# Early expert tiles as plain loads from rows put in expert order during attention; row and list entry of a column sent together at the end of a turn

## The chip, the cores and the metric

One core of one Trainium2 chip. The metric is the device time of the kernel in microseconds, median of several executions.

## The reference, cut to what matters

A transformer layer over 32 sequences of 274 tokens (1 class token, 196 image patches, 77 text tokens), width 192, so 8768 tokens: patch embedding, causal attention with 12 heads of 16, then a mixture of experts.

```
h = concat(tok(x), txt)                      # [32, 274, 192]
h = h + attn(layernorm(h))                   # 12 heads, rope, causal
g = layernorm(h)
route_c = argmax(softmax(g @ Wsc)); dropped = rank by probability within the expert >= N / 4
route_u = argmax(softmax(g @ Wsu))
out = h + ffn(g, common expert route_c) + dropped * ffn(g, unique expert route_u)
ffn(x) = gelu(x @ W1 + b1) @ W2 + b2         # 192 -> 768 -> 192, 4 common and 4 unique experts
```

## The kernel before, in words

The program has two blocks with a barrier between them. Each engine has its own list of instructions and takes them strictly in order; SP issues the plain transfers, POOL the indirect ones.

**Attention block** (`attention`). It runs in turns: turn t brings sequence t in and carries older ones through later steps (a lag in turns stands beside each step's name in the tables STEADY and ROUNDS). In one turn PE does the embedding of sequence t, the products of QKV, three rounds of scores for row maxima (M0, M1, M2; one DVE reduction each, L843), three rounds of scores for the exponentials (S0, S1, S2; L461), and so on. The rounds share one set of four PSUM banks, so PE may not start S1 before DVE has read M1. In program order DVE does per turn: the output row `h` (L950), the statistics, the normalised row `xn2` (L856, which waits for POOL's `rstd`, L721), the second half of the embedding (L987), statistics (L847, L852), the reduction of M1 (L843). POOL masks the probabilities (`causal`, L728), makes the inverse roots (L719, L721), and at the end of three turns in four (turns 12 to 14, 16 to 18, ..., 36 to 38) sends list entries for three columns of 128 tokens: `send_ids` (L122), an indirect transfer of 8 bytes a token to its place in `list_d`, which is in expert order. For that DVE has ranked the tokens (`position`). The rows themselves (448 numbers: the normalised row laid out for the products, and `h`) go by plain transfers to `rows_d`, in token order (L320, L323). Every fourth turn (t = 9, 13, ...) also deals with the last 18 tokens of four sequences (tails).

**Experts block** (`experts`). Tiles of 256 tokens of one expert; 44 tiles are worked on here, 40 in straight code, then a loop over groups of four. Per tile SP loads the weights `W` (1443 KB, buffers of four tiles) and the tile's list `L`; POOL gathers the 256 rows by the numbers of the list (`gather`, L1280 and L1283, two indirect transfers), and writes the result rows to the output by the same numbers (`send`, L1291 and L1310, two indirect transfers). PE does `up(t)`, the transposes of the rows of tile t+1 (`turn`), `down(t-1)`. ACT and DVE split W into a high and a low part, half by half (L1438, L1536), before `up` can use it. DVE finishes a tile with L1546 and L1555; the semaphore `y_ready` then says that W and X of the tile are free. In tiles 0 to 8 DVE and PE also search the thresholds of dropping (tests, L1560 to L1568); in tiles 9 to 12 ties, drops and the lists of unique experts follow; in tiles 13 to 30 POOL sends four columns of the unique list per tile (L122). From tile 35 on a tile adds to rows of the output that it fetches first (`fetch`, `base_rows`).

SP's order in the experts block for a tile t from the fourth on:

```
load_list(t)
wait_apart(sp, y_ready, t.n - (DEPTH - 1))
load_w(t)
```

and POOL's: gather(t), the column sends of tiles 13 to 30, send(t-3).

Of the kernel before, what the change touches and what calls it, by code (L numbers as in the profile page):

```python
# [33 lines left out]
NX = 4  # L34
# [16 lines left out]
RC = DX + D  # L51
NOWHERE = 2.0 ** 14
# [46 lines left out]
class Routed:  # L99


    def __init__(self, sb):
# [14 lines left out]
        self.cnt = sb("cnt", [P, NX])  # L117

# [7 lines left out]
def attention(nc, A, K, rows_d, list_d, out):  # L126

    ctx = ExitStack()
    with ctx:
# [65 lines left out]
        nobody = sb("nobody", [P, RN * 2 // P])  # L195
        mx = sb("mx", [P, UNIT, 2])
# [36 lines left out]
        listed = sem("listed")  # L233

# [23 lines left out]


        @block.sync  # L260
        def _(sp):
# [9 lines left out]

            for t in map(Turn, range(TURNS)):
                if t.t == 0:
# [430 lines left out]
        def _(pool):  # L704
            for x in (rr, rrt, nm, *ht, *QKT):
                pool.memset(x[:], 0.0).then_inc(zeroed, 1)
            pool.wait_ge(zeroed, 10)
# [32 lines left out]
            for t in map(Turn, range(TURNS)):  # L740
# [40 lines left out]
                u, part = divmod(t.t - 12, 4)  # L781
                if 0 <= u < NG - 1 and part < 3:
                    if part == 0:
                        pool.wait_ge(pos_ready, u + 1)
                    if t.t == 12:
# [3 lines left out]
            pool.wait_ge(listed, 16 * UNIT * (NG - 1))  # L789


        @block.vector
        def _(dve):
# [148 lines left out]

            for t in map(Turn, range(TURNS)):
# [110 lines left out]
                if t.tail[12] is not None:  # L1054
                    position(t.tail[12])
                if t.tail[0] is not None:
# [10 lines left out]
class Tile:  # L1067
# [19 lines left out]

    def based(self):

        return self.at_least(FIXED)  # L1090
# [10 lines left out]
SPREAD, PER_TILE = SEARCH + 4, 4  # L1101
assert SEARCH * TESTS >= 27 and SPREAD + COLS // PER_TILE < FIXED - 3 and COLS % PER_TILE == 0
# [17 lines left out]
def experts(nc, A, K, rows_d, list_d, out):  # L1120

    ctx = ExitStack()
    with ctx:
# [29 lines left out]
        counts = sb("counts", [P, 2 * NX])  # L1153
        more = sb("more", [P, 2 * NX, KTH])
        nt = sb("nt", [P, 2 * NX])
        skip = sb("skip", [P, 2 * NX])
        first = sb("first", [P, 2 * NX])
        past = sb("past", [P, TILES, 2 * NX - 1])
        moved = sb("moved", [P, TILES, 2 * NX - 1])
        tex = sb("tex", [P, TILES])  # L1160
        wrow = sb("wrow", [P, TILES], U32)
        lrow = sb("lrow", [P, TILES], U32)
# [8 lines left out]
        X = [sb(f"X{i}", [P, 2, RC]) for i in range(DEPTH)]  # L1171
# [22 lines left out]
        x_in = sems("rows_in")  # L1194
# [35 lines left out]
        def _(sp):  # L1230
# [3 lines left out]

            def load_list(t):
                if t.at_least(DEPTH):

                    wait_apart(sp, list_in[t.i], t.quad * 16)
# [3 lines left out]
            def body(t):  # L1242
                if t.number == 0:
                    sp.wait_ge(placed, 1)
                    for i in range(DEPTH):
                        load_w(Tile(0, i))
                    sp.wait_ge(listed, 16 * UNIT)
                    for i in range(DEPTH):
                        load_list(Tile(0, i))
                if t.at_least(DEPTH):  # L1250
                    if t.number == FIXED:
# [3 lines left out]
                    load_list(t)  # L1255
# [7 lines left out]
        def _(pool):  # L1263
            for c in range(COLS - UNIT, COLS):
                send_ids(pool, K, list_d, 0, c, listed)
            for x in (*X, *base):
                pool.memset(x[:], 0.0).then_inc(cleared, 1)
            pool.wait_ge(cleared, 2 * DEPTH)
# [3 lines left out]

            def gather(t):

                wait_apart(pool, list_in[t.i], t.quad * 16 + 16)
                if t.at_least(2):
                    wait_apart(pool, x_in[(t.i - 2) % DEPTH], t.before(2).quad * 32 + 32)
                if t.at_least(DEPTH):
# [470 lines left out]
```

## Time and profile before

| | |
|---|---|
| median of 3 executions | 1564.82 us (1561.38 to 1564.93) |
| the profiled execution, its own time | 1560.94 us |
| its span | 1559.2 us |
| PE busy | 1276.5 us (82%) |
| DVE busy | 791.0 us (51%) |
| ACT busy | 557.2 us (36%) |
| POOL busy | 692.4 us (44%) |
| mean granted TensorE clock | 0.908 |
| moved by DMA | 142.57 MB |

The span reaches from the first to the last instruction; the execution's own time is 1.7 us more. Attention fills the span up to about 979 us, the experts block begins at 987 us. Busy time of POOL includes the time in which it makes the descriptors of an indirect transfer (about 1 us each). A granted clock of 1.0 is 2.4 GHz and one of 0.5 is 1.2 GHz.

### The profile page before, as it was taken

What the parts mean: (1) busy time and instruction counts of PE and PEld (TensorE: products, weight loads), DVE (VectorE), ACT (ScalarE), POOL (GpSimd) and SP (SyncE); (2) the same over time, 40 slices, a digit from 0 to 9 for tenths busy, and PEclk for the clock granted to TensorE, in tenths of its full rate; (3) what the DMA queues carried; (4) which work ended last, traced back from release to release, by engine and by line L of the source; (5) the groups of instructions that cost most, each with busy time, mean ns of one, the idle gap of its engine ahead of it and who ended that gap; (6) DMA issues with size and microseconds to landing.
All of it is one profiled execution on the core that took longest, in us unless ns stands there. A gap on an engine that the chain in (4) does not pass through costs nothing. (4 is left out here: it accounts for less than half of the span.)

```text
span 1559.2 us, 33675 instructions
## 1 busy us (share of the span) xinstructions
PE 1276.5 (82%) x13104; PEld 1086.9 (70%) x13104; DVE 791.0 (51%) x1851; ACT 557.2 (36%) x958; POOL 692.4 (44%) x1037
## 2 busy tenths in 40 slices
PE   1589999999999999999999975059967768789554
PEld 1467777778778777777777764059867768789554
DVE  2354656565575666565665643239863333334231
ACT  0123344434334343434344441025433333345231
POOL 2123334233534434443444343425547777765453
PEclk7699999999999999999999996569998888899788
DMA  3201111111312212122212011536654555566430
GB/s 107 71 18 48 42 62 47 46 62 40 72 35 55 57 53 59 37 72 38 70 38 48 25 41 39 102 98 220 226 182 141 163 191 167 168 222 213 142 122 18
DMA packets 69187, 142.57 MB, mean 91 GB/s; under 512 B 20711, under 2 KB 53462, under 8 KB 63399
## 3 DMA queue, kind: packets, MB, share of 16 engines
q1 hardware_dynamic: 53702, 113.42, 24.1%
q0 software_dynamic: 15328, 27.00, 5.9%
q8 instruction: 106, 1.74, 0.5%
q14 instruction: 51, 0.41, 0.1%
HBM read 111.86 MB, written 31.87 MB: 92 GB/s over the span
## 5 line engine op out<-in xcount | busy, mean ns | idle before, releaser
L728 POOL TENSOR_SCALAR_AFFINE_SELECT PT<-PT 128x512 f32<-128x512 f32 x192 | 117.3, 634 | 300.4 <-ACT PT L617 300.4
L617 ACT ACTIVATE PT<-round_banks 128x1752 f32<-128x1752 f32 x96 | 156.6, 1631 | 169.2 <-PE round_banks L461 169.2
L1379 PE MATMUL y_ps<-W,Gl 128*128 128x192 f32 x1056 | 204.1, 355 | 2.3 <-issue 2.3
L843 DVE TENSOR_REDUCE nm<-round_banks 128x12 f32<-128x1536 f32 x96 | 168.6, 1757 | 66.6 <-PE round_banks L434 63.8
L1379 PEld LDWEIGHTS y_ps<-W,Gl 128*128 128x128 f32 x1056 | 195.0, 213 | 2.6 <-issue 2.6
L1458 ACT ACTIVATE Gl<-h_ps,W 128x256 f32<-128x256 f32 x264 | 115.8, 474 | 182.0 <-PE h_ps L1369 169.9
L122 POOL DMA_INDIRECT list_d<-meta,pos x144 | 147.5, 1024 | 65.6 <-issue 39.9
L1350 PE MATMUL xt_ps<-ident,X 128*128 128x128 f32 x88 | 28.6, 343 | 151.5 <-DMA X<-rows_d,gid 151.4
L1369 PE MATMUL h_ps<-XH,Wh 128*128 128x256 f32 x528 | 148.3, 298 | 3.5 <-DVE XH L1529 3.3
L378 PE MATMUL gen<-w_emb,xT 128*128 128x192 f32 (+1 forms) x768 | 142.4, 337 | 7.6 <-DMA ident<-in_ident_dram 7.6
L1369 PE MATMUL h_ps<-XH,Wl 128*128 128x256 f32 x528 | 140.6, 287 | 0.0
L378 PEld LDWEIGHTS gen<-w_emb,xT 128*128 128x128 f32 (+1 forms) x768 | 119.0, 171 | 15.6 <-DMA ident<-in_ident_dram 7.6
L1350 PEld LDWEIGHTS xt_ps<-ident,X 128*128 128x128 f32 x88 | 15.1, 172 | 156.2 <-DMA X<-rows_d,gid 135.1
L1310 POOL DMA_INDIRECT out_dram<-Y,sid x88 | 93.5, 1062 | 66.2 <-POOL sid L1291 28.7
L461 PEld LDWEIGHTS round_banks<-QKT 32*128 32x128 f32 x2304 | 94.2, 186 | 38.1 <-DVE nm L843 18.5
L1283 POOL DMA_INDIRECT X<-rows_d,gid x88 | 98.1, 1115 | 50.3 <-POOL gid L1280 35.9
L1536 DVE TENSOR_TENSOR Wl<-W,Wh 128x768 fp32r<-128x768 f32 x88 | 84.3, 959 | 70.4 <-ACT Wh L1438 67.4
L461 PE MATMUL round_banks<-QKT 32*128 32x146 f32 (+2 forms) x2304 | 108.6, 316 | 4.6 <-DVE nm L843 2.8
L1369 PEld LDWEIGHTS h_ps<-XH,Wh 128*128 128x128 f32 x528 | 103.8, 197 | 4.3 <-issue 4.3
L1369 PEld LDWEIGHTS h_ps<-XH,Wl 128*128 128x128 f32 x528 | 103.7, 196 | 0.0
L737 POOL TENSOR_TENSOR rr<-ropeA,ropeB 128x384 f32<-128x384 f32 x64 | 66.1, 1034 | 83.0 <-DVE ropeB L878 82.9
L434 PE MATMUL round_banks<-QKT 32*128 32x256 f32 (+1 forms) x1536 | 92.4, 356 | 0.0
(233 smaller groups left out, 2482.9 us busy)
## 6 DMA issues: line engine op xcount, KB each, us to landing
W<-in_experts_dram SPq DMA_DIRECT2D x44, 1443.0 KB, 7.0
xT<-in_xT_dram SPq DMA_DIRECT2D x32, 591.0 KB, 4.1
rows_d<-xn SPq DMA_DIRECT2D x32, 256.0 KB, 3.4
rows_d<-h SPq DMA_DIRECT2D x32, 192.0 KB, 3.7
out_dram<-h SPq DMA_DIRECT2D x32, 192.0 KB, 5.7
QKT<-mT SPq DMA_DIRECT2D x192, 2.0 KB
list_d<-meta,pos POOLq DMA_INDIRECT x144, 5.8
h<-in_txt_dram SPq DMA_DIRECT2D x32, 44.2 KB
```

The lines of the kernel that those rows point to most:

```text
L122: pool.indirect_dma_start(list_d[:, :], bass.IndirectOffsetOnAxis(K.pos[:, kind, c:c + 1], 0), K.meta[:, kind, c, :], None, bounds_check=2 ...
L378: mm = pe.matmul(g[0:m, 0:D], xT[b % 2][:, c, cols], w_emb[:, c, :], start=(c == 0), stop=(c == EC - 1))
L434: mm = pe.matmul(R[:, i, at:at + (k + 1) * P], q[rows, j, tok(k)], q[rows, JG + j, 0:(k + 1) * P], start=False, stop=True, skip_group_chec ...
L461: mm = pe.matmul(R[:, i, at:at + n], q[rows, JG + j, klo:klo + P], q[rows, j, qlo:qlo + n], start=True, stop=True, skip_group_check=True)
L617: act.activation(PT[(JG * b + j) % 2][:], R[:, :, 0:438], ACT.Exp, scale=SCALE).then_inc(exps, 1)
L728: pool.affine_select(x[:, :, at:at + P], x[:, :, at:at + P], [[0, GH], [1, P]], ALU.is_ge, 0.0, base=0, channel_multiplier=-1)
L843: dve.tensor_reduce(nm[:, 12 * j:12 * j + 12].rearrange("p (h r) -> p h r", r=3), R[:, :, 0:3 * P].rearrange("p h (r k) -> p h r k", k=P), ...
L1283: pool.indirect_dma_start(X[t.i][:, k, :], None, all_rows, bass.IndirectOffsetOnAxis(gid[t.par][:, k:k + 1], 0), bounds_check=N - 1, oob_i ...
L1310: pool.indirect_dma_start(out_rows, bass.IndirectOffsetOnAxis(sid[t.i][:, k:k + 1], 0), Y[t.i][:, k, :], None, bounds_check=N - 1, oob_is_ ...
L1369: mm = pe.matmul(h_ps[f % 3][:, 0:ROWS], w[t.par][:, cols], x, start=(k == 0), stop=(k == len(products) - 1))
L1379: mm = pe.matmul(y_ps[t.par][:, k * D:(k + 1) * D], Gl[t.par][:, f, k * P:(k + 1) * P], W[t.i][:, W2O + f * D:W2O + (f + 1) * D], start=(f ...
L1458: act.activation(Gl[t.par][:, f, :], h_ps[f % 3][:, 0:ROWS], ACT.Gelu, bias=W[t.i][:, B1O + f:B1O + f + 1]).then_inc(g_ready, 1)
```

## The change

A second table in DRAM, `sorted_d`, holds rows in expert order: 450 numbers, the 448 of `rows_d`, the scale, and the token's number. The first 26 tiles (EARLY) take whole tiles of tokens of the first 28 sequences from it.

- SP, one turn ahead, loads three columns of rows from `rows_d` to a buffer `stage` in SBUF (two halves).
- POOL, at the end of the same 21 turns as before, copies scale and number into the three rows of each lane (two small copies), waits for them, and sends for each of the three columns the row (1800 bytes a token, indirect, to `sorted_d`) and then the list entry: six indirect transfers in place of three.
- DVE works out which expert and rows the first 26 tiles have at turn 37 (`early_tiles`, some 14 small operations).
- In the experts block tiles 0 to 25 have no list and no gather. SP loads X of the tile with one plain transfer of 461 KB, as soon as the block begins for tiles 0 to 3, and from tile 4 on after the result rows of tile t-4 have landed (`y_out`), since their numbers lie in X. That load stands ahead of the load of W(t) on SP. POOL only sends: its order is now send(t-3), then the column sends, five a tile in tiles 13 to 25 and two a tile from 26 on.
- From tile 26 on tiles work as before, but the copy of the numbers for a tile's gather and send is made a step earlier, and gathers of tiles 26 to 29 also wait for `y_out` of tile t-4.

```
+def send_row(pool, K, sorted_d, row, c, sent):
+    pool.indirect_dma_start(sorted_d[:, :], bass.IndirectOffsetOnAxis(K.pos[:, 0, c:c + 1], 0), row,
+                            None, bounds_check=NX * RN - 1, oob_is_err=False).then_inc(sent, 16)
...
@@ attention, SP @@
+            def load_stage(n):
+                u, part = divmod(n, GROUP)
+                half = n % 2
+                if n >= 2:
+                    sp.wait_ge(sorted_out[half], 16 * GROUP * (n // 2))
...
+                for k in range(GROUP):
+                    at = GROUP * part + k
+                    if at < UNIT - 1:
+                        sp.dma_start(stage[:, half, k, 0:RC],
+                                     rows_d[4 * u + at // 2, at % 2 * P:(at % 2 + 1) * P, :]).then_inc(staged[half], 16)
...
             for t in map(Turn, range(TURNS)):
+                n = staging(t.t + 1)
+                if n is not None:
+                    load_stage(n)
@@ attention, POOL @@
-                    for c in range(u * UNIT + 3 * part, u * UNIT + 3 * part + 3):
-                        send_ids(pool, K, list_d, 0, c, listed)
+                    pool.tensor_copy(stage[:, half, :, RC], K.meta[:, 0, cs, 0]).then_inc(ready, 1)
+                    pool.tensor_copy(stage[:].bitcast(U32)[:, half, :, RC + 1], C["ids"][:, cs]).then_inc(ready, 1)
+                    pool.wait_ge(staged[half], staged_by(n))
+                    pool.wait_ge(ready, 2 * n + 2)
+                    for k in range(GROUP):
+                        send_row(pool, K, sorted_d, stage[:, half, k, :], GROUP * n + k, sorted_out[half])
+                        send_ids(pool, K, list_d, 0, GROUP * n + k, listed)
@@ experts, SP @@
+            def load_sorted(t):
+                if t.number >= DEPTH:
+                    sp.wait_ge(y_out[t.i], t.quad * 32)
+                row = sp.value_load(lrow[0:1, bass.ds(t.n, 1)], min_val=0, max_val=NX * RN - ROWS)
+                sp.dma_start(X[t.i][:], sorted_d[bass.ds(row, ROWS), :].rearrange("(p k) c -> p k c", k=2)).then_inc(sorted_in[t.i], 16)
...
-                    load_list(t)
+                    if t.sorted():
+                        load_sorted(t)
+                    else:
+                        load_list(t)
                     wait_apart(sp, y_ready, t.n - (DEPTH - 1))
                     load_w(t)
@@ experts, POOL @@
+                wait_apart(pool, y_ready, t.n - (DEPTH - 1))
+                if t.number is not None and t.number < EARLY + DEPTH:
+                    pool.wait_ge(y_out[t.i], t.quad * 32)
...
             def body(t):
-                gather(t)
+                if not t.sorted():
+                    gather(t)
```

How it moves instructions. **POOL at the end of a turn** (before, then changed; `UsbT` and `rstd` are the next turn's first work):

```order
L729 AFFINE_SELECT PT<-PT 128x4x18
L122 DMA list_d<-meta,pos 77824x2 x3
L748 COPY UsbT<-Usb 128x3x18
L719 TENSOR_SCALAR veps<-mv 128x2
L721 TENSOR_TENSOR rstd<-veps,minus_half 128x2
```

```order
L810 AFFINE_SELECT PT<-PT 128x4x18
L873 COPY stage<-meta 128x3
L874 CAST stage<-route_consts 128x3
L166 DMA sorted_d<-stage,pos 38912x450
L160 DMA list_d<-meta,pos 77824x2
L166 DMA sorted_d<-stage,pos 38912x450
L160 DMA list_d<-meta,pos 77824x2
L166 DMA sorted_d<-stage,pos 38912x450
L160 DMA list_d<-meta,pos 77824x2
L829 COPY UsbT<-Usb 128x3x18
L800 TENSOR_SCALAR veps<-mv 128x2
```

Two copies and three transfers more stand ahead of `UsbT` and `rstd`.

**SP in the experts block**, one tile (before, then changed; TENSOR_LOAD reads a row number into a register):

```order
L1239 TENSOR_LOAD lrow
L1239 ISA x2
L1240 ISA
L1240 DMA L<-list_d 128x4
L1232 TENSOR_LOAD wrow
L1232 ISA x2
L1233 ISA
L1233 DMA W<-in_experts_dram 128x2886
```

```order
L1354 TENSOR_LOAD lrow
L1354 ISA x2
L1355 ISA
L1355 DMA X<-sorted_d 128x900
L1347 TENSOR_LOAD wrow
L1347 ISA x2
L1348 ISA
L1348 DMA W<-in_experts_dram 128x2886
```

The load of X has the place of the load of the list, ahead of W.

**POOL in tiles 13 to 25**, one tile (before, then changed):

```order
L122 DMA list_d<-meta,pos 77824x2 x4
L1291 CAST sid<-L 128x2
L1310 DMA out_dram<-Y,sid 8768x192 x2
L1280 CAST gid<-L 128x2
L1283 DMA X<-rows_d,gid 128x448 x2
```

```order
L1445 DMA out_dram<-Y,X 8768x192 x2
L160 DMA list_d<-meta,pos 77824x2 x5
```

The gather and both casts are gone, and one more column send is there.

## Rows read from the trace of the kernel before

**Rows 1.** The page, part 2: PE's busy tenths in 40 slices of 39 us
```profile
PE   1589999999999999999999975059967768789554
```

**Rows 2.** Busy time by stretch, experts part: columns PE, PEld, DVE, ACT, POOL, clock, DMA
```profile
1054.00:1128.00 74.00, 72.56 (x515) 68.54 (x515) 66.69 (x189) 36.73 (x74) 39.87 (x48) 1.00 0.71 230
...
1180.00:1325.50 145.50, 110.36 (x698) 108.62 (x697) 49.06 (x84) 54.75 (x109) 105.20 (x118) 0.86 0.53 175
...
1325.50:1430.20 104.70, 86.82 (x581) 85.47 (x581) 40.75 (x70) 45.40 (x91) 70.11 (x81) 0.90 0.63 207
```

**Rows 3.** Timeline, POOL at a turn's end (start, us, what, idle before)
```profile
611.32 0.97 POOL L122 DMA_INDIRECT list_d<-meta,pos  x1 [0.30 <-issue]
...
612.28 0.25 POOL L748 COPY UsbT<-Usb 128x54 f32<-128x54 f32 x1
```

**Rows 4.** Timeline, POOL, a tile's send
```profile
1063.41 1.03 POOL L1310 DMA_INDIRECT out_dram<-Y,sid  x1 [0.83 <-POOL sid L1291]
```

**Rows 5.** The waits from 1000 us on: total, times, longest
```profile
PE xt_ps L1350 <- DMA X<-rows_d,gid: 151.4, 17, 49.2
```

**Rows 6.** Timeline, SP's queue, ACT and DVE, tiles without column sends
```profile
1389.13 0.34 SPq L1233 DMA_DIRECT2D W<-in_experts_dram  x1
...
1397.19 0.34 SPq L1233 DMA_DIRECT2D W<-in_experts_dram  x1
...
1405.79 0.83 ACT L1438 ACTIVATE Wh<-W 128x768 fp32r<-128x768 f32 x1
...
1411.63 0.56 DVE L1546 TENSOR_TENSOR Yb<-y_ps,W 128x384 f32<-128x384 f32 x1 [1.49 <-PE y_ps L1379]
```

**Rows 7.** Timeline, DVE and PE in the same turn
```profile
613.67 1.11 DVE L856 TENSOR_SCALAR xn<-h,mv,rstd 128x128 f32<-128x128 f32 x4 [0.22 <-POOL rstd L721]
...
616.60 0.35 DVE L987 TENSOR_TENSOR h<-gen,base 69x192 f32<-69x192 f32 x1 [1.82 <-PE gen L378]
...
617.93 1.76 DVE L843 TENSOR_REDUCE nm<-round_banks 128x12 f32<-128x1536 f32 x1 [0.17 <-PE round_banks L434]
...
619.94 1.12 PE L461 MATMUL round_banks<-QKT 32*128 32x274 f32 x24
```

**Rows 8.** Timeline, POOL, the turn after a group's first sends
```profile
584.92 0.23 POOL L748 COPY UsbT<-Usb 128x54 f32<-128x54 f32 x1 [0.52 <-ACT Usb L621]
```

**Rows 9.** Timeline of PE, and the stretch 909 to 916 us
```profile
911.75 2.03 PE L461 MATMUL round_banks<-QKT 32*128 32x274 f32 x24 [1.86 <-DVE nm L843]
...
909.00:916.00 7.00, 4.86 (x49) 3.77 (x42) 2.88 (x5) 1.63 (x1) 1.00 (x3) 0.51 0.36 67
```

**Rows 10.** Timeline, DVE where the pipeline drains
```profile
945.97 1.11 DVE L856 TENSOR_SCALAR xn<-h,mv,rstd 128x128 f32<-128x128 f32 x4 [5.37 <-POOL rstd L721]
```

**Rows 11.** Timeline, DVE, SP's queue, ACT and PE where the experts begin
```profile
987.39 0.16 DVE L1503 TENSOR_TENSOR counts<-cnt,route_consts 128x4 f32<-128x4 f32 x1 [8.09 <-PEq L129]
...
991.31 4.76 SPq L1233 DMA_DIRECT2D W<-in_experts_dram  x4
...
1006.28 1.58 ACT L1438 ACTIVATE Wh<-W 128x768 fp32r<-128x768 f32 x2 [32.51 <-DMA W<-in_experts_dram]
...
1029.47 0.55 PE L1369 MATMUL h_ps<-XH,Wh 128*128 128x256 f32 x1 [1.68 <-DVE XH L1529]
```

**Rows 12.** The chain that ended last: start, us, what (landings)
```profile
1461.04 5.93 DMA out_dram<-Y,sid
...
1469.42 2.69 DMA base_rows<-out_dram,sid
```

**Rows 13.** DMA issues: count, KB each, us to landing
```profile
out_dram<-Y,sid POOLq DMA_INDIRECT x88, 3.9
...
W<-in_experts_dram SPq DMA_DIRECT2D x44, 1443.0 KB, 7.0
```

**Rows 14.** Timeline, ACT and DVE, tiles with the search
```profile
1071.99 0.83 ACT L1438 ACTIVATE Wh<-W 128x768 fp32r<-128x768 f32 x1
...
1079.64 0.75 DVE L1555 SCALAR_TENSOR_TENSOR Y<-Yb,L,X 128x192 f32<-128x192 f32 x2
```

More of the change, by code:

```diff
@@ L51 @@
 RC = DX + D
+RW = RC + 2
+GROUP = 3
+EARLY = -(-(N - N // NG - NX * (ROWS - 1)) // ROWS)
 NOWHERE = 2.0 ** 14
@@ L257, in stored, with staging, staged_by @@
             return 48 * (b // 2 + 1)
+        def staging(t):
+            u, part = divmod(t - 12, 4)
+            return GROUP * u + part if 0 <= u < NG - 1 and part < GROUP else None
+        def staged_by(n):
+            return sum(16 * (GROUP if m % GROUP < GROUP - 1 else GROUP + 3) for m in range(n % 2, n + 1, 2))
         @block.sync
@@ L1055, in _ @@
                     position(t.tail[12])
+                if t.t == 4 * (NG - 2) + 13:
+                    early_tiles()
                 if t.tail[0] is not None:
@@ L1086, in at_least, with sorted, gathers, lists @@
         return self.number is None or self.number >= n
+    def sorted(self):
+        return self.number is not None and self.number < EARLY
+    def gathers(self):
+        return (self.quad - len(range(self.i, EARLY, DEPTH))) * 32 + 32
+    def lists(self):
+        return (self.quad - len(range(self.i, EARLY, DEPTH))) * 16 + 16
     def based(self):
@@ L1100 @@
 TIES, DROPS, PLACE = SEARCH, SEARCH + 1, SEARCH + 2
-SPREAD, PER_TILE = SEARCH + 4, 4
-assert SEARCH * TESTS >= 27 and SPREAD + COLS // PER_TILE < FIXED - 3 and COLS % PER_TILE == 0
+SPREAD = SEARCH + 4
+BEFORE = [sum(5 if n < EARLY else 2 for n in range(SPREAD, t)) for t in range(FIXED - 3)]
+assert SEARCH * TESTS >= 27 and BEFORE[-1] >= COLS
 def tiles(eng, body, load_last, finish):
@@ L1117, in tiles, with experts @@
     finish(Tile(last, DEPTH - 1, since))
-def experts(nc, A, K, rows_d, list_d, out):
+def experts(nc, A, K, rows_d, sorted_d, list_d, out):
     ctx = ExitStack()
@@ L1152, in experts @@
         drop = sb("drop", [P, COLS])
[L1153 to L1162, printed above, removed]
+        wrow, lrow, counts, first = K.wrow, K.lrow, K.counts, K.first
+        past = sb("late_past", [P, TILES - EARLY, 2 * NX - 1])
+        moved = sb("late_moved", [P, TILES - EARLY, 2 * NX - 1])
+        tex = sb("late_tex", [P, TILES - EARLY])
         last_quad = sb("last_quad", [1, 2], U32)
@@ L1170, in experts @@
         W = [sb(f"W{i}", [P, WCOLS]) for i in range(DEPTH)]
-        X = [sb(f"X{i}", [P, 2, RC]) for i in range(DEPTH)]
+        X = [sb(f"X{i}", [P, 2, RW]) for i in range(DEPTH)]
         base = [sb(f"base_rows{i}", [P, 2, D]) for i in range(DEPTH)]
@@ L1326, in body @@
                         fetch(t.before(2))
+                if t.number is not None and t.number < STATIC - 1:
+                    if t.number >= EARLY - 1:
+                        pick(t.next())
+                    if EARLY <= t.before(2).n < FIXED:
+                        number(t.before(2))
+                if t.number is not None and SPREAD <= t.number < FIXED - 4:
+                    if t.number == SPREAD:
+                        pool.wait_ge(placed, 2)
+                    for c in range(min(BEFORE[t.number], COLS), min(BEFORE[t.number + 1], COLS)):
+                        send_ids(pool, K, list_d, 1, c, spread_out)
                 if t.number == STATIC - 1:
@@ L1668, in build @@
         rows_d = nc.dram_tensor("rows_d", [B, S, RC], F32).ap()
+        sorted_d = nc.dram_tensor("sorted_d", [NX * RN, RW], F32).ap()
         list_d = nc.dram_tensor("list_d", [2 * NX * RN, 2], F32).ap()
-        attention(nc, A, K, rows_d, list_d, out)
-        experts(nc, A, K, rows_d, list_d, out)
+        attention(nc, A, K, rows_d, sorted_d, list_d, out)
+        experts(nc, A, K, rows_d, sorted_d, list_d, out)
     return nc
```

158 lines of the change are left out of this document (108 added, 50 removed).

## The prediction, on record before the changed kernel was run

> **What bounds the kernel now.** I read the slices first: in the attention block PE is at nine tenths or more from the third slice on [rows 1], so whatever makes PE wait there is added to the time. Then the experts block by stretches [rows 2]. ACT has nine instructions a tile, so the first stretch holds eight tiles (0 to 8, with the search): 74.0 / 8 = 9.25 us each, DVE busy 66.7 of 74. The second holds twelve (tiles 12 to 24): 12.1 us each, with POOL the engine that never rests: its four column sends of 0.97 + 0.30 us [rows 3], two sends and two gathers of about 1.03 + 0.30 and two casts with a wait of 0.83 [rows 4] fill a tile, and PE waits for the gathered rows, 151 us in the block, 49 of them before the first tile [rows 5]. The third holds ten tiles in 104.7 us, half with column sends and half at the pace of two loads of W, 8.06 us [rows 6].
>
> **Attention: POOL at the end of a turn.** Added are two copies (as the copy of 0.25 us [rows 3]), a wait for them (0.83 [rows 4]) and three indirect transfers, the nearest row for which is the send of 1.03 with 0.30 before it [rows 3, 4]: 0.45 + 0.83 + 3 x 1.33 = 5.25 us. Behind them in POOL's list is the `rstd` for which DVE's L856 already waits 0.22 us [rows 7], so nothing covers them there. From then on DVE has 1.82 + 0.17 us of slack before it must reduce M1 [rows 7]; the reduction ends 5.25 - 2.0 = 3.25 us later, and PE's S1, which follows its end by 0.25 us [rows 7] and shares the banks, starts that much later. In the turn after a group's first sends POOL has 0.52 us in hand and a little more behind it [rows 8]; I take 2.5 us. Turns 13 to 31 hold 15 such turns in five groups of three: 5 x (2.5 + 3.25 + 3.25) = **45 us**. PE has nothing to give it back with [rows 1].
>
> **The clock.** After a wait of 1.86 us PE's 24 products of L461 took 2.03 us, against 1.12 in a full turn, and the granted clock of the 7 us from 909 us was 0.51 [rows 7, 9]: it was at the lower level, 1.2 GHz, nearly throughout. The waits that I forecast are longer and come two or three times in four turns. In such 7 us PE does what takes 3.8 us at the upper level (by 2.03 against 1.12), so a fall costs up to 3.2 us. I count 2.8 us for the ten longer waits and none for the five shorter: **28 us**. The Trainium skill says the same of a kernel whose waits recur (TensorE: Matmul & The Clock Gate, HAM oscillation): each of its longer waits throttles PE anew. By a reading in which waits of 3 us leave the clock alone, the sum would be 28 us less; that is rival 1.
>
> **The drain.** In the last turns DVE waits for POOL's `rstd` outright, 5.37 us [rows 10]; the turns 33, 34 and 35 follow sends, and I take 4.1 (some slack is left in the first) + 5.2 + 5.2 = **14.5 us**. The last three turns' sends then stand one behind the other on POOL after the last-but-one ranking: 3 x 5.25 = 15.75 us, so the next block begins 16 us later than 987.4 [rows 11] by this alone; it waits for POOL, so `early_tiles` on DVE (some 14 small operations, 4 us) is hidden behind these sends, and would cost up to 4 us without them.
>
> **The first tile.** Before, W was issued 3.9 us into the block, tile 0's landed 15.0 us later, and the first product began at 1029.47 [rows 11], since lists and gathers followed. Now X and W are issued at 1.1 us intervals from the start. The block begins at 1003.1, W(0) is issued by 1005.0, and lands 15 to 20 us later (33% more bytes are in flight); with 16.5 us and 3.3 us for the splits (twice the 1.58 of a pair [rows 11], an estimate) the first product is at 1024.8 on the same scale: **-4.5 us**, the 15.75 paid for.
>
> **Tiles 4 to 25: a new loop.** The load of X(n+4) waits for the landing of tile n's result rows, and W(n+4) stands behind it on SP. Steps from the end of DVE's L1555 on tile n, y(n): POOL's two sends 0.3 + 1.33 = 1.65 to the start of the second [rows 4]; its landing, 3.9 in the middle of all and 5.93 in the loaded tail [rows 12, 13], taken as 4.7; SP 0.75 and 1.1 for X's and W's issue (the former from Y's end to row 1397.19); W's landing, 7.0 in the middle [rows 13], with X beside it and at most 8.6 as 1397.19 to 1405.79 went without a wait [rows 6], taken as 7.8. Sum 16.0, where before it was 0.75 + 7.8. Then ACT splits W(n+4), at 1405.79 in the old trace, and in the same round DVE finishes tile n+2: L1546 at 1411.63 after a wait of 1.49, Y 1.4 later [rows 6], so 7.3 us, 5.8 without that wait. So y(n+2) follows y(n) by 16.0 + 5.8 = 21.8 us, **10.9 us a tile**. With the search's operations in DVE's list it is 1079.64 + 0.75 - 1071.99 = 8.4 instead of 5.8 [rows 14]: 24.4 us, 12.2 a tile. POOL's own sum with five column sends, 2.65 + 5 x 1.28 = 9.05 us, lies below both, so the relief on POOL is not what sets the pace.
>
> Tiles 0 to 8: 4 x 24.4 - 74.0 = **+23.6 us**. Tiles 8 to 12 (ties and drops, one long wait for DVE): no change. Tiles 12 to 24: 6 x 21.8 - 145.5 = **-14.7 us**. Tiles 24 to 34: W goes out at `y_ready` again; four tiles with gathers that wait for landings and two column sends, about 9.9 us of POOL each, and six at 8.1: 88, **-17 us**. From tile 35 nothing changes. The memsets of X that are gone ran while W loaded; they cost and give nothing.
>
> On the landing of the sends the rows and the Trainium skill differ (DMA: Bandwidth & Descriptors, Anatomy of one DMA): its fit, 2.0 us plus bytes over 436 GB/s, gives an estimate of 2.2 us for one send of 96 KB, and with it the loop would be 2.5 us shorter per pair of tiles, the sum some 25 us less. The rows were taken under this kernel's load, so I go by them; the short landing is rival 3.
>
> **Sum.** 45 + 28 + 14.5 - 4.5 + 23.6 - 14.7 - 17 = +75 us on the profiled execution's 1561: 1636. That execution lies 3.9 us under the median of the runs, so the forecast is **1640 us**, slower; its own range is 1615 to 1668.
>
> **Rivals.**
> 1. *The clock holds* through waits of 3 us: 47 us instead of 75, 1612 us. For it: what the trace shows is one place only, and PE had been waiting off and on before it. Against: that one wait was shorter than those forecast [rows 9]. Chance 0.18.
> 2. *Both costs at their upper ends*: the clock falls in all 15 turns, at 3.4 us (+23), sends land in 5.9 us (+1.2 per pair of tiles, ten pairs, +12) and W in 8.6 (+8): 1683 us. Likewise if SP, which in one turn of four waits for sends of the turn just past, brings a turn's other loads late. Chance 0.17.
> 3. *The landing is short*: at 2.7 us, as a fetch of the same size took [rows 12], and W 7.0, a pair takes 2.8 us less: -28, 1612 us. Chance 0.10.
> 4. *POOL's relief pays in full*, the other side: tiles 12 to 24 at POOL's 9.05 us give -37 instead of -14.7 and the search tiles stay at 9.25, so the block gains 58 with the first tile. It decides if y(n) to W(n+4) takes 12.3 us or less, and wins only if a turn with sends grows by less than (58 - 14.5) / 15 = 2.9 us, clock included. At 1 us a turn it gives 1565 - 58 + 29.5 = 1536 us. For it speaks that POOL is what sets 12.1 us now [rows 2, 5]; against it the 0.22 us for which `rstd` is already late [rows 7]. Chance 0.12.
>
> That the change doesn't do what it says is ruled out by the order of the instructions: 26 plain loads of X, 63 row sends. The forecast keeps 0.43.
>
> **Numbers.** The range reaches from 1572 (most of rival 4 left out) to 1692 (past rival 2). A measurement of this kernel can tell about 0.3% from no change, 5 us. Faster by more: rival 4 but for a little, 0.11. Within: 0.03. Slower: 0.86.
>
> **What would show it.** In the new trace: `rstd` some 5 us later after the end of causal(., 2) in turns 13 to 15, 17 to 19 and so on, DVE's L856 waiting for it, and PE's S1 waiting about 3 us for the reduction; turns of 29 us and more in place of 26, and a clock under 1.0 in the attention stretches. Experts begin near 1090 us (987 + 45 + 28 + 14.5 + 16). ACT's first half of W waiting for its DMA in tiles 4 to 25, tiles of 11 us there and 12 in the search, SP waiting for `out_dram`. I am wrong if attention grows by less than 40 us, if POOL is without rest in tiles 13 to 25, or if those tiles take 9 us.

## The result, and the profile after

| | before | changed |
|---|---|---|
| median of 8 executions | 1562.42 us (1555.94 to 1564.93) | 1617.31 us (1611.61 to 1621.32) |
| profiled execution, its span | 1559.2 us | 1615.6 us |
| mean granted TensorE clock | 0.908 | 0.902 |
| POOL busy | 692.4 us | 684.9 us |
| moved by DMA | 142.57 MB | 170.14 MB |

The changed kernel is **slower**: ratio 1.0354, 95% interval 1.0331 to 1.0377. The forecast was 1640 us; the time lies in its own range, near the lower end.

The page of the changed kernel: part 1, then PE and the clock in 40 slices of 40 us, then two DMA rows (count, KB, us to landing).

```profile
PE 1295.0 (80%) x13104; PEld 1100.8 (68%) x13104; DVE 800.9 (50%) x1874; ACT 556.7 (34%) x958; POOL 684.9 (42%) x1035
...
PE   1689999998998998998898876316878787699554
...
PEclk7799999999999999999999987558898988899877
...
W<-in_experts_dram SPq DMA_DIRECT2D x44, 1443.0 KB, 7.5
X<-sorted_d SPq DMA_DIRECT2D x26, 450.0 KB, 3.6
```

Beside [rows 1] PE now has eights among its nines through attention, and where the kernel before was at nine tenths in the first expert slices it has eight and seven. PE's busy total hardly moved (1276.5 to 1295.0): what grew is waiting.

Next, busy time by stretch of the changed kernel (PE, PEld, DVE, ACT, POOL, clock, DMA share, GB/s). The first line is one group of four attention turns, then come the expert tiles 0 to 8, 12 to 24, and 24 to 34, each from Y to Y:

```profile
596.41:715.51 119.10, 109.56 (x1313) 87.03 (x1312) 68.44 (x161) 43.95 (x71) 55.90 (x98) 0.97 0.27 81
...
1109.60:1205.88 96.28, 78.92 (x517) 75.81 (x516) 66.16 (x191) 36.92 (x73) 18.18 (x16) 0.89 0.49 167
...
1256.57:1395.38 138.81, 109.90 (x696) 107.83 (x695) 48.87 (x85) 54.49 (x108) 86.74 (x87) 0.88 0.59 192
1395.38:1483.51 88.13, 81.88 (x582) 81.38 (x581) 40.72 (x70) 45.33 (x91) 55.12 (x64) 0.96 0.70 229
```

The same four turns took 108.52 us before, at a clock of 1.00:

```profile
580.01:688.53 108.52, 106.10 (x1313) 84.80 (x1312) 67.41 (x162) 43.96 (x71) 46.43 (x83) 1.00 0.21 53
```

A group costs 10.6 us more. Compared with [rows 2], tiles 0 to 8 went from 74 to 96 us with POOL almost idle (40 to 18 us busy), tiles 12 to 24 only from 145.5 to 139 although POOL lost its gathers.

**Where the 56.4 us between the two spans came from**, read by the same DVE instruction in both traces (the addition behind WO in each attention turn, Y of each tile in the experts):

| part | forecast | measured |
|---|---|---|
| start up to 147 us, untouched by the change | 0 | -7.0 |
| attention, five groups of three turns | +73 (45 waits, 28 clock) | +55.5 |
| drain | +14.5 | +17.8 |
| last sends and first tile, to Y of tile 0 | -4.5 (the sends counted in) | -9.2 |
| tiles 0 to 8 | +23.6 | +22.4 |
| tiles 8 to 12 | 0 | -1.2 |
| tiles 12 to 24 | -14.7 | -6.7 |
| tiles 24 to 34 | -17 | -16.7 |
| the rest | 0 | +1.5 |

One turn with sends, in the timeline of POOL (start, us, what, idle before), from the end of the causal masks to `rstd`:

```profile
656.99 0.19 POOL L873 COPY stage<-meta 128x3 f32<-128x3 f32 x1
657.12 0.19 POOL L874 CAST stage<-route_consts 128x3 uint32<-128x3 f32 x1
658.19 1.09 POOL L166 DMA_INDIRECT sorted_d<-stage,pos  x1 [0.88 <-POOL stage L874]
...
664.69 0.97 POOL L160 DMA_INDIRECT list_d<-meta,pos  x1 [0.31 <-issue]
665.66 0.25 POOL L829 COPY UsbT<-Usb 128x54 f32<-128x54 f32 x1
...
666.19 0.72 POOL L802 TENSOR_TENSOR rstd<-veps,minus_half 128x2 f32<-128x2 f32 x1
```

and in the timelines of DVE and PE, what waits for it:

```profile
667.05 1.66 DVE L949 TENSOR_SCALAR xn<-h,mv,rstd 128x128 f32<-128x128 f32 x4 [5.02 <-POOL rstd L802]
...
669.69 1.72 DVE L936 TENSOR_REDUCE nm<-round_banks 128x12 f32<-128x1536 f32 x1
...
671.47 0.74 PE L541 MATMUL round_banks<-QKT 32*128 32x274 f32 x8 [2.89 <-DVE nm L936]
```

DVE's wait of 0.22 us [rows 7] has become 5.02, its two later waits of 1.82 and 0.17 us are used up, and the rest reaches PE: 2.89 us ahead of S1, where there was no wait. The clock then falls once: the 16 us from that wait on show 0.89,

```profile
671.00:687.00 16.00, 15.12 (x174) 11.82 (x174) 11.08 (x30) 6.89 (x10) 4.00 (x7) 0.89 0.01 2
```

which is 16 x 0.11 = 1.8 us lost to the lower level, 1.2 GHz. 2.9 + 1.8 = 4.7 us is about what the turn grew by (4.6, twice a group; the turn after the first sends grew by 1.4, the fourth by nothing).

In the experts block the new loop of two tiles stands in the trace step by step; Y of tile 14, its second send, X and W of tile 18 on SP, the split of that W on ACT, Y of tile 16 (timelines of DVE, POOL, SP's queue and ACT, one behind the other):

```profile
1278.46 0.74 DVE L1693 SCALAR_TENSOR_TENSOR Y<-Yb,X 128x192 f32<-128x192 f32 x2
...
1281.29 0.97 POOL L1445 DMA_INDIRECT out_dram<-Y,X  x1 [0.30 <-issue]
...
1285.74 0.34 SPq L1355 DMA_DIRECT2D X<-sorted_d  x1
1286.85 0.34 SPq L1348 DMA_DIRECT2D W<-in_experts_dram  x1
...
1296.13 0.84 ACT L1582 ACTIVATE Wh<-W 128x768 fp32r<-128x768 f32 x1 [5.41 <-DMA W<-in_experts_dram]
...
1301.13 0.75 DVE L1693 SCALAR_TENSOR_TENSOR Y<-Yb,X 128x192 f32<-128x192 f32 x2
```

2.8 + 4.5 + 1.1 + 9.3 + 5.0 = 22.7 us for two tiles. ACT stands 5.4 us for W here; from 1095 to 1360 us the waits sum to (total, times, longest):

```profile
POOL out_dram L1445 <- DVE Y L1693: 148.2, 20, 29.2
...
ACT Wh L1582 <- DMA W<-in_experts_dram: 69.8, 14, 6.9
```

POOL now waits for DVE. The work taken off it was replaced by a wait, as the forecast had it.

### The profile page after: what moved, and what is told of

Same layout as the page of the kernel before. It is cut to its first block and busy times, and to the rows that moved or that the text cites. A ratio compares the mean times of both kernels' runs of the same rounds, so it can differ in the third digit from the quotient of the medians.

```text
span 1615.6 us, 33845 instructions
## 1 busy us (share of the span) xinstructions
PE 1295.0 (80%) x13104; PEld 1100.8 (68%) x13104; DVE 800.9 (50%) x1874; ACT 556.7 (34%) x958; POOL 684.9 (42%) x1035
## 2 busy tenths in 40 slices
DMA packets 78711, 170.14 MB, mean 105 GB/s; under 512 B 18846, under 2 KB 59269, under 8 KB 72922
## 5 line engine op out<-in xcount | busy, mean ns | idle before, releaser
L1523 PE MATMUL y_ps<-W,Gl 128*128 128x192 f32 x1056 | 197.5, 347 | 2.3 <-issue 2.3
L1513 PE MATMUL h_ps<-XH,Wh 128*128 128x256 f32 x528 | 155.8, 311 | 42.6 <-DVE XH L1666 42.6
L1523 PEld LDWEIGHTS y_ps<-W,Gl 128*128 128x128 f32 x1056 | 187.0, 205 | 2.6 <-issue 2.6
L160 POOL DMA_INDIRECT list_d<-meta,pos x144 | 143.4, 996 | 52.4 <-issue 42.2
L1513 PE MATMUL h_ps<-XH,Wl 128*128 128x256 f32 x528 | 148.0, 300 | 0.0
L1513 PEld LDWEIGHTS h_ps<-XH,Wh 128*128 128x128 f32 x528 | 111.2, 211 | 45.8 <-issue 45.8
L949 DVE TENSOR_SCALAR xn<-h,mv,rstd 128x128 f32<-128x128 f32 (+1 forms) x192 | 86.4, 505 | 101.4 <-POOL rstd L802 79.9
L1445 POOL DMA_INDIRECT out_dram<-Y,X x52 | 53.9, 1036 | 168.3 <-DVE Y L1693 154.0
L1582 ACT ACTIVATE Wh<-W 128x768 fp32r<-128x768 f32 x88 | 73.9, 842 | 120.5 <-DMA W<-in_experts_dram 116.1
L1513 PEld LDWEIGHTS h_ps<-XH,Wl 128*128 128x128 f32 x528 | 110.6, 209 | 0.0
L474 PE MATMUL gen<-w_qkv,xnT 97*128 97x192 f32 (+1 forms) x256 | 93.6, 449 | 0.0
```

The source lines that it names most:

```text
L160: pool.indirect_dma_start(list_d[:, :], bass.IndirectOffsetOnAxis(K.pos[:, kind, c:c + 1], 0), K.meta[:, kind, c, :], None, bounds_check=2 ...
L474: pe.matmul(o, xTs[:, 0, tok(k)], w[:, 0, cols], start=True, stop=False)
L1513: mm = pe.matmul(h_ps[f % 3][:, 0:ROWS], w[t.par][:, cols], x, start=(k == 0), stop=(k == len(products) - 1))
L1523: mm = pe.matmul(y_ps[t.par][:, k * D:(k + 1) * D], Gl[t.par][:, f, k * P:(k + 1) * P], W[t.i][:, W2O + f * D:W2O + (f + 1) * D], start=(f ...
```

## The experiments

The kernel before took 1555.8 to 1562.4 us on the chips used, so where two experiments are compared the ratios decide.

**1. The attention half alone, and its two parts.** The first kernel puts the changed attention block (staging, copies, row sends) ahead of the experts block of the kernel before. The second leaves out the POOL part (SP's wait for earlier sends is then one for the earlier loads), the third the SP part:

```
@@ second: attention, POOL @@
-                    pool.tensor_copy(stage[:, half, :, RC], K.meta[:, 0, cs, 0]).then_inc(ready, 1)
-                    pool.tensor_copy(stage[:].bitcast(U32)[:, half, :, RC + 1], C["ids"][:, cs]).then_inc(ready, 1)
-                    pool.wait_ge(staged[half], staged_by(n))
-                    pool.wait_ge(ready, 2 * n + 2)
...
-                        send_row(pool, K, sorted_d, stage[:, half, k, :], GROUP * n + k, sorted_out[half])
@@ third: attention, SP @@
-                    load_stage(n)
@@ third: attention, POOL @@
-                    pool.wait_ge(staged[half], staged_by(n))
```

Expected of the attention half alone:

> The changed kernel's attention half (staging, copies, row sends, sorted rows in DRAM) with the experts half of the kernel before, which gathers all tiles' rows and does not read the sorted ones. It isolates what the first half costs. Tile 0's result came 57.1 us later in the changed kernel, with a start in plain loads worth about 4.5 to 20 us, so before 1562 plus 60 to 80: 1635 us, 1622 to 1645. The experts block should take what it took before from its start to its end (574 us).

Of the loads alone:

> As the last, without the two copies and the three row sends on POOL: only the loads of stage on SP, with their waits for stored rows, and the list sends of before. No row is written in sorted order (that part is left out; the experts half of before does not need it). Theory (POOL's end of turn is the cost): within 5 us of the kernel before, 1562. Rival (SP's order, staging loads and DMA traffic cost in attention): at least half of the last kernel's extra, 1597 us or more.

Of the copies and sends alone:

> As the first of this call, without the loads of stage on SP: copies and row sends on POOL as in the changed kernel, but what they send is zeros beside factor and list entry (the sorted rows' contents are left out). Theory (POOL): within 8 us of the kernel with both, about 1630, 1618 to 1642. Rival (SP and traffic): within 20 us of the kernel before, below 1582.

Measured, against 1555.77 us of the kernel before on the same chip: attention half 1638.38 us (ratio 1.0526, 1.0485 to 1.0568), loads alone 1556.88 (1.0008, 0.9983 to 1.0032), copies and sends alone 1628.37 (1.0487, 1.0442 to 1.0533). The loads of `stage` by themselves cost nothing; the sends (with the two copies) by themselves cost nine tenths of the whole, and the intervals of first and third overlap. In the third kernel's attention waits and in the second's:

```profile
DVE xn L913 <- POOL rstd L767: 42.8, 14, 5.2
```

```profile
DVE xn L904 <- POOL rstd L767: 7.5, 16, 1.3
```

The kernel before has 6.4 us here. The reading by SP's loads is out; that by the traffic of the row sends is not separated here, and falls with experiment 2. The search tiles of the first kernel ran at 9.25 us as in [rows 2]; so the 22 us that tiles 0 to 8 lost are the experts half's own.

**2. The sends spread over two turns.** At a turn's end only the first of three columns is sent; the others go ahead of the third causal mask of the next turn, where POOL had waited 7.6 us.

```
@@ attention, SP @@
-                n = staging(t.t + 1)
+                n = staging(t.t)
@@ attention, POOL, turn @@
+                n = staging(t.t - 1)
+                if n is not None:
+                    for k in range(1, GROUP):
+                        send_column(n, k)
                 if t.at is not None:
                     causal(t.at, 2)
...
-                    for k in range(GROUP):
-                        send_row(pool, K, sorted_d, stage[:, half, k, :], GROUP * n + k, sorted_out[half])
-                        send_ids(pool, K, list_d, 0, GROUP * n + k, listed)
+                    send_column(n, 0)
```

> In attention, of a group's three columns only the first is sent at the turn's end; the second and third (row and list entry) go in the middle of the next turn, ahead of the third causal mask, where POOL stands idle for some 7 us; the loads of a group go out one turn later on SP, in the turn of the first send. The experts block is untouched. Theory (the cost in attention is POOL's 5.2 us at a turn's end, ahead of rstd): end-of-turn work on POOL is then two copies, the wait and one row send less two list sends, about what it was before (+0.5 us), so DVE's wait for rstd falls from 53 to below 15 us, and attention and drain give back 50 to 65 us: 1555 us, 1545 to 1575. Rival (SP's waits for the earlier sends, the staging loads or the DMA traffic delay the turn): within 10 us of the changed kernel's 1617. Rival (the clock was already down by itself): half the gain.

Measured: 1540.89 us against 1557.65, ratio 0.9907 (0.9875 to 0.9938). Attention turns have the length they had before to 0.1 us, up to the drain: 27.2, 26.2, 29.1, 26.1 us. All 63 row sends are still made and the same 170.14 MB moved, and they cost nothing there; the drain is 2 us longer than before. That is 14 us under the number expected and under its range: 50 to 65 us were expected back from attention and drain, and 71 came. The change of place turned a loss of 3.5% into a gain of 0.9%, small but with an interval clear of 1. (SP's loads moved by a turn as well; by experiment 1 they cost nothing.)

**3. W ahead of X on SP.** Nothing but the order of two transfers:

```
-                    if t.sorted():
-                        load_sorted(t)
-                    else:
+                    if not t.sorted():
                         load_list(t)
                     wait_apart(sp, y_ready, t.n - (DEPTH - 1))
                     load_w(t)
+                    if t.sorted():
+                        load_sorted(t)
```

> SP issues W(n+4) first and then waits for the landing of tile n's result rows before X(n+4); nothing else changes. Theory (W stands on SP behind a wait for a landing, and so paces tiles 4 to 25): a pair of search tiles falls from 24 to 26 us to 18 to 19, a pair of tiles 12 to 24 from 22.3 to 23.5 us to some 18.3, ACT's wait for W (69.8 us in the changed kernel between 1095 and 1360 us) falls below 20, and the time is 1569 us, 1560 to 1580. X, 450 KB in 3.6 us, is early enough for PE at two tiles' distance. Rival (W is late because 28 MB more go through the DMA engines): its landing stays at 7.5 us and tiles at 11 to 12 us; 1607 us or more. A third reading, that X now comes late in W's place and PE waits for it as long: the sum stays within 10 us of the changed kernel, with PE's wait in place of ACT's.

Measured: 1593.15 us against 1557.65, ratio 1.0227 (1.0187 to 1.0267): by the ratios 20 us better than the changed kernel, not 48. ACT's wait for W has gone from tiles 12 to 24 (0.6 us for 40.2); in its place, in that kernel's waits of the stretch:

```profile
PE xt_ps L1494 <- DMA X<-sorted_d: 18.0, 7, 4.2
```

Tiles 0 to 8 took 80.9 us instead of 96.3, so most of the gain lies there; tiles 12 to 24 took 134.1 instead of 138.8, in pairs of 20.5 to 24.7 us. So the third reading holds nearly in full for tiles 12 to 24: X, issued behind the landing, reaches PE's transposes late as well, in the same round of two tiles. The loop was named by what stood last in it (W); its cause is the wait for a landing on SP, whichever load stands behind it.

**4. Spread sends and W ahead together.**

> Both edits together: the columns' sends spread over two turns, and W ahead of X on SP. They touch different blocks, so the gains add: changed kernel 1617 less 48 less 62 = 1507 us, 1495 to 1525, faster than the kernel before by 3 to 4 per cent. If the rivals hold for one of the two, the time is that of the other edit alone (1569 or 1555).

Measured: 1522.95 us against 1557.65, ratio 0.98 (0.9752 to 0.9849). By the ratios W ahead is worth 17 us here and 20 without the spread sends, so the two gains add. The time lies in its range, near the upper end: the sum had taken 48 us for W ahead, more than experiment 3 gave, and 62 for the spread sends, less than experiment 2 gave.

**5. No landing in the loop.** POOL copies the tile's numbers out of X, and sends by the copy, so X need not wait for the landing of the results. The copy of tile n stands in POOL's list behind the sends of tile n-1 and ahead of the next five column sends:

```
@@ experts, SP @@
                 if t.number >= DEPTH:
-                    sp.wait_ge(y_out[t.i], t.quad * 32)
+                    sp.wait_ge(sid_ready, t.number - (DEPTH - 1))
+                    sp.wait_ge(y_ready, t.number - (DEPTH - 1))
@@ experts, POOL, number @@
+                if t.sorted():
+                    pool.wait_ge(sorted_in[t.i], t.quad * 16 + 16)
+                    pool.tensor_copy(sid[t.i][:], X[t.i][:].bitcast(U32)[:, :, RC + 1]).then_inc(sid_ready, 1)
+                else:
                     pool.tensor_copy(sid[t.i][:], list_ids(t)).then_inc(sid_ready, 1)
@@ experts, POOL, turn of tile t @@
-                    if EARLY <= t.before(2).n < FIXED:
+                    if 0 <= t.number - 2 < FIXED:
                         number(t.before(2))
@@ experts, POOL, send @@
-                    ids = X[t.i][:].bitcast(U32)[:, k, RC + 1:RC + 2] if t.sorted() else sid[t.i][:, k:k + 1]
+                    ids = sid[t.i][:, k:k + 1]
```

> The changed kernel with one edit in the experts block: POOL copies the two ids out of X into the tile's sid while the tile is being worked on, and sends by sid, so that X(n+4) and W(n+4) both go out as soon as Y of tile n is done, and nothing on SP waits for a landing of results. Theory (the loop of two tiles runs through that landing, first by W and, once W is put ahead, by X): pairs of search tiles fall to 18.1 to 18.5 us, as in the kernel before, pairs of tiles 12 to 24 to POOL's own sum, 2 sends at 1.3, 5 column sends at 1.3 and a copy, 9.4 to 10 us a tile, 19 to 20 a pair; tiles 0 to 8 96 to 74 us, tiles 12 to 24 139 to 118: 1617 less 43 = 1574, 1565 to 1585. Rival (W and X land late for their bytes): pairs stay at 20 to 22 us as with W ahead, 1590 or more.

Measured: 1564.07 us against 1556.79, ratio 1.0047 (1.0025 to 1.007): by the ratios 48 us better than the changed kernel, and 10 us under the number expected; tiles 8 to 12, for which nothing had been counted, took 41.8 us for 50.7. Tiles 0 to 8 and 12 to 24 by stretch:

```profile
1106.65:1182.33 75.68, 72.71 (x514) 68.42 (x513) 66.14 (x191) 36.82 (x73) 22.23 (x24) 1.00 0.66 227
...
1224.08:1345.15 121.07, 99.06 (x698) 96.47 (x697) 48.98 (x84) 55.09 (x109) 94.71 (x104) 0.96 0.67 218
```

96.3 us became 75.7 and 138.8 became 121.1, at a higher DMA share than in the changed kernel (0.66 for 0.49, 0.67 for 0.59): bytes a second were not what limited that one. The rival by bytes is out here: W landed in 7.7 us (median), hardly later than the 7.5 of the changed kernel. W still holds ACT for 30 us between tiles 12 and 24, for another reason. X and W do not go out as soon as Y is done, but when POOL gets to its copy:

```profile
1276.65 0.75 DVE L1695 SCALAR_TENSOR_TENSOR Y<-Yb,X 128x192 f32<-128x192 f32 x2
...
1280.78 0.22 POOL L1425 COPY sid<-X 128x2 uint32<-128x2 uint32 x1
...
1281.76 0.33 SPq L1356 DMA_DIRECT2D X<-sorted_d  x1
1282.89 0.34 SPq L1348 DMA_DIRECT2D W<-in_experts_dram  x1
```

That is 5.1 us from the start of Y to the issue of X, where tile 12 had 1.55 (1224.08 to 1225.63); in between POOL is still at its column sends and at the two result sends of the tile before. So from tile 16 on POOL's list paces the tiles again. A copy placed further ahead was not tried. Tiles 13 to 15 took 7.8 to 8.6 us each and tiles 16 to 23 8.3 to 10.4; tile 24 took 21.5 (experiment 8).

**6. Spread sends and numbers apart: the best of all.**

> The spread sends in attention and the ids apart, together: 1541 less some 22 in tiles 0 to 8 and 15 in tiles 12 to 24 = 1504 us, 1495 to 1514, the best of all. Rival (bytes): as with spread sends and W ahead, 1523.

Measured: 1494.22 us against 1556.79, ratio 0.9592 (0.9537 to 0.9647), **4.1% faster than the kernel before**, 10 us under the number expected and just under its range. In the attention waits

```profile
DVE xn L956 <- POOL rstd L802: 10.3, 8, 5.0
...
PE round_banks L541 <- DVE nm L943: 2.5, 3, 1.9
```

PE waits 2.5 us for the reduction, where the changed kernel had

```profile
PE round_banks L541 <- DVE nm L936: 36.4, 16, 3.2
```

**7. How much slack there is.** The same, with two columns at the turn's end and one in the gap.

> As the last, but two of a group's three columns are sent at the turn's end and one in the gap of the next turn. It measures the slack: by the rows POOL's end of turn grows over the kernel before by two copies, the wait and two row sends less one list send, 0.45 + 0.83 + 2.66 - 1.28 = 2.7 us, and DVE has 2.0 us in hand. Theory (what exceeds the slack of 2 us reaches PE, and the clock falls only after waits of 3 us): about 0.7 us in two turns of each four, 8 us in all with the drain, 1512, 1506 to 1520. A reading without slack (all of POOL's delay reaches PE): 15 turns at 2.7 us and the clock, 45 us or more, 1549. A reading in which only whole turns of three sends throttle: no difference.

Measured: 1504.43 us against 1556.79, ratio 0.9671 (0.962 to 0.9723), 10 us more than with one column. The intervals of the two ratios overlap, but on this chip all four executions with two columns (1501.6 to 1507.2) lie above all four with one (1489.0 to 1498.4). DVE's wait for `rstd` in such a turn, and PE's ahead of S1:

```profile
638.21 1.82 DVE L956 TENSOR_SCALAR xn<-h,mv,rstd 128x128 f32<-128x128 f32 x4 [2.36 <-DMA out_dram<-h]
...
642.79 1.12 PE L541 MATMUL round_banks<-QKT 32*128 32x274 f32 x24 [0.40 <-DVE nm L943]
```

`rstd` ended 0.14 us before that DVE instruction, so the wait is POOL's, whatever the line names. The two later turns of a group grew by 0.5 us each, with the clock at its upper level; some 5 us came in five groups and some 7 in the drain, nearly all of them in one turn, in which the wait for `rstd` grew from 4.97 to 7.50 us and the clock fell from 0.89 to 0.77. In the groups a delay of 2.7 us on POOL (by the rows) costs 0.5, one of 4.8 costs 4.6: nothing up to some 2 us, all of it behind that, and the clock besides where PE's wait becomes long. At what length of wait it falls is not told by these runs (below).

**8. A stall that is left.** In the kernel of experiment 6 PE waits 11.8 us for the first gathered tile (tile 26), behind five column sends on POOL. Moving the gather ahead of them:

```
@@ experts, POOL, body @@
-                if not t.sorted():
+                if t.number is None:
                     gather(t)
...
                     if t.number >= EARLY - 1:
                         pick(t.next())
+                        gather(t.next())
```

> The kernel with spread sends and ids apart, with the gather of the next tile put ahead of the column sends in POOL's list from tile 25 on. There PE waited 11.8 us for the rows of the first gathered tile, whose gather stood behind five column sends of 1.28 us. Theory (the stall at the change from plain loads to gathers is this queue): the gather starts 6.4 us earlier, the stall falls to some 5 us, tiles 24 to 28 may gain 1 to 2 us more: 1494 less 8 = 1486 us, 1481 to 1491. Rival (the wait is for the list's load or for the landing of the gather itself): within 2 us of 1494.

Measured: 1502.42 us against 1562.04, ratio 0.9622 (0.9592 to 0.9653): no gain where 8 us were expected; the intervals of the two ratios overlap. The gather did start 7 us earlier (2.7 us behind Y of tile 23 for 9.7), but PE's waits for gathered rows from 1262 to 1306 us only went from 13.3 us, nearly all in one, to two of about the same length:

```profile
PE xt_ps L1504 <- DMA X<-rows_d,gid: 10.9, 2, 5.6
```

The next tile's gather stands behind five column sends and two result sends in its turn. So the place of one gather was not the limit; that it is POOL's whole load in those tiles is read from the timeline, not shown by a run. Taking the column sends out of tiles 24 and 25 was not tried.

## Why the prediction was right, and where it was off

**Side and mechanisms held, the sum partly by luck.** The forecast lies 22.7 us above the result: 3.9 for the step from the profiled execution to the median, 7.0 for the start, which the change does not touch, and 11.5 for the terms. In these, 17.5 us too much for attention and 7.1 for the first tile and tiles 0 to 12 stand against 13.1 us too little in the drain, tiles 12 to 24 and behind. That POOL's longer end of turn delays `rstd`, DVE, and PE's S1, is shown by experiments 1, 2 and 7; that the landing of results in SP's list makes a loop of two tiles, by 3 and 5. The profile gave both before the run: a wait of 0.22 us on `rstd`, and SP's order.

**POOL's end of turn: 5.25 us.** Measured from the first copy (656.99) to the copy of UsbT (665.66) 8.67 us, less three list sends at 1.28: 4.8 us. The three row sends cost 1.28 to 1.39 each, as the list sends do, with 1800 bytes a token instead of 8. **Waits of PE:** 3.25 us forecast, 2.8 to 2.9 measured (3.2 once); the turn after the first sends 2.5 forecast, 1.4 measured. Together some 36 us instead of 45.

**The clock was the mis-sized term.** The step said up to 3.2 us a fall and counted 2.8 for ten waits, 28 us. The falls came where they were expected, after both longer waits of a group, and once more in the first group's first turn, but each took some 1.8 us, 20 us in all (a group's mean clock of 0.97 in 119 us says the same, 3.6 us). The price can be checked without the mean: in experiment 3, whose attention block is that of the changed kernel, and in experiment 1's first kernel one turn had the same wait of 2.8 us and no fall, and took 29.1 us where the same turn takes 30.7 in the changed kernel. The waits of PE with and without a fall, and the turn without one (columns as above):

```profile
371.08 1.16 PE L541 MATMUL round_banks<-QKT 32*128 32x274 f32 x24 [1.65 <-DVE nm L936]
```

```profile
649.70 1.12 PE L541 MATMUL round_banks<-QKT 32*128 32x274 f32 x24 [2.81 <-DVE nm L936]
...
633.98:663.13 29.15, 25.69 (x323) 20.45 (x323) 15.71 (x35) 10.17 (x16) 14.90 (x26) 1.00 0.26 74
```

The first is the changed kernel's, and behind it the clock was 0.70 from 370 to 375 us; the others are experiment 3's. So the length of the wait alone does not decide whether the clock falls, and the reading of experiment 7 that it falls only after waits of 3 us does not hold. The price had been taken from the stretch 909 to 916 us [rows 9], 7 us at 0.51 at the end of attention, where PE waits off and on; in the middle PE was full before and after the wait and was back at the upper level sooner. Rows of one state had been used for another. The Trainium skill's rule (TensorE: Matmul & The Clock Gate, HAM oscillation), that recurring waits throttle PE anew each time, agrees with the trace in kind for nearly every longer wait; the size came from the trace only. Rival 1, the clock holding, did not happen, though its number, 1612 (rival 3's too), lies nearest to the result: the time alone would have credited it.

**The drain**: 17.8 for 14.5, in three turns that grew by 4.2, 10.1 and 3.4 us. In the second DVE's wait for `rstd` went from 5.38 to 10.16 us, 4.8 more, as POOL's longer end gives; the rest came with a clock of 0.68 where it had been 1.00, and the clock was left out of this term.

**The last sends** cost 14.9 us for 15.75 (block start less drain), but this is a hit by luck. The three groups' work on POOL grew by 13.8 us; on top of it POOL waited 5.7 us for the load of `stage`, a wait that the sum had at nothing. In SP's list that load stands behind the landing of earlier row sends, and went out at 1044.80 us, 7.6 us after the last of them:

```profile
1055.12 0.98 POOL L166 DMA_INDIRECT sorted_d<-stage,pos  x1 [5.74 <-DMA stage<-rows_d]
```

Against it, the first group began 0.7 us sooner behind the last addition behind WO, and from the last send to the next block's first work there were 6.1 us where there had been 10.0.

**The first tile**: W(0) was in use 10.7 us after its issue, where 15 to 20 us were taken; another 5 us of gain.

**The loop**: 21.8 us for two tiles forecast, 22.7 in the example, by 22.3 on average. Its steps missed by up to 1.5 us in both directions: from second send to X's issue 4.5 us (5.5 forecast), W's landing 9.3 (7.8). The landing of a send, 4.0 us by the median, lies between the 4.7 of the sum and the 2.2 us estimated from the Trainium skill's fit (DMA: Bandwidth & Descriptors, Anatomy of one DMA), nearer to the sum: going by the rows was right, and rival 3 wrong. Tiles 12 to 24 brought 6.7 instead of 14.7 us: 2.7 by the loop's 22.3 us in five pairs, and 5.3 because the pair at tile 24 took 27.1 us. There PE waits 6.7 us for tile 26's rows, the change from plain loads to gathers, which the sum had let begin without a wait (see experiment 8).

**Rival 4**, POOL's relief paying in full, stated its two conditions: a loop that ends in 12.3 us and a turn that grows by less than 2.9. Neither held in the changed kernel: y(14) to the use of W(18) took 16.9 us, and the 15 turns grew by 3.7 us each. In experiment 6 the second holds (turns grow by nothing) and the first for four of the ten tiles 12 to 21 (9.0 to 14.5 us). Its time of 1536 us is undercut there by 42: the kernel before was 8 us quicker on that chip than the 1565 that the rival starts from, attention and drain cost 2 us instead of 29.5, and the block gained 64 us instead of 58, though in other places: 24 us in tiles 12 to 24 for 37, but 10 in tiles 8 to 12, for which nothing had been set down, 10 for 4.5 at the first tile and 22 for 17 in tiles 24 to 34.

## What to carry to other kernels

Moving work from a busy stage to an engine that is idle on average pays only at the place where that engine is idle: 63 sends cost 4.9% where all of them stood ahead of an instruction that others wait for, and 2 us, all of them in the drain, once two of three stood in a gap of the next turn. When a buffer carries what a send still needs (here the row numbers), copy the small part out; otherwise the buffer's next load waits for a landing, and everything behind it in that queue does too. Look at where the copy itself stands: behind a row of other work it becomes the next thing to be waited for. And an order of two loads behind a wait is no cure if both are needed in the same round; ask which wait closes the loop, not which load is seen late.

## What the runs showed of the hardware that was not expected

**The start differs from execution to execution** with the same instructions: the first addition behind WO came at 140.06 us in the changed kernel, at 140.23 in experiment 5 and at 148.80 in experiment 3, whose attention blocks are the same; in the kernel before it came at 147.02. The stretch 80 to 160 us in the kernel before and in the changed one:

```profile
80.00:160.00 80.00, 73.35 (x804) 54.96 (x801) 42.01 (x75) 25.27 (x41) 23.80 (x45) 0.91 0.11 35
```

```profile
80.00:160.00 80.00, 72.31 (x850) 54.93 (x852) 45.08 (x81) 28.16 (x45) 26.58 (x49) 1.00 0.11 35
```

0.09 x 80 = 7.2 us of clock are the whole difference of 7.0. A comparison of two single profiles carries this; the medians are taken over several executions.

**An indirect send's time on POOL does not depend on the bytes of a row**: in the turn above 0.97 to 1.09 us for rows of 1800 bytes (L166), and 0.97 to 0.98 for list entries of 8 (L160), 0.30 us between them.

**The name beside a wait can mislead**: at 397.81 us of the changed kernel, and in experiment 7, DVE's wait for `rstd` stands as one for the store `out_dram<-h`. `rstd` had ended 0.14 us before; the kernel waits there only for a store of two turns earlier; and at 667.05 us the same wait, of the same 5.02 us, has `rstd` beside it.
